# A graph network kernel on one Trainium2 core: the ramps of the code marks in PSUM as float32 instead of SBUF as bf16

## The chip, the cores and the metric

The program runs on one core of a Trainium2 chip. The metric is the device time of the kernel in microseconds, as the median of several runs; the profile is one further execution, recorded by the hardware profiler.

## The reference

Four graph layers run one after another on 3125 nodes of 128 features, joined by 53125 edges sorted by destination. Each is `x = x + layer(relu(layernorm(x)))`:

```python
edge_index = jnp.stack([src, dst])
h = jnp.maximum(_layernorm(x, axis=-1), 0.0)
x = x + _L0_gnn_ref(h, edge_attr_64, W1, b1, W2, b2, U1, c1, U2, c2, edge_index)   # MLP on [x[src], attr], segment_sum over dst
...
x = x + _L1_gnn_ref(h, edge_index, edge_weight, ...)    # GCN: degree-normalised h[row] summed over col
...
x = x + _L2_gnn_ref(h, edge_index, edge_type_20, ...)   # 3 hops: x[tail] * relation[type] summed over head
...
x = x + _L3_gnn_ref(h, edge_index, ...)                 # attention with 8 heads, softmax over edges of a node
```

All four need, for every edge, the row of one end node and a sum over the edges of the other.

## The kernel before, in words

The nodes lie in 25 windows of 125. Before the first layer, a stage called "places" sorts the 53125 edges by window, once by destination and once by source. An edge lies on one of 128 lanes and in one of 416 columns (`EJ`); each column is handled as one unit. The sorted order has 440 tiles (`T`) of 128 edges. The stage does three things of interest here, on different engines:

- **The rows of the edges** are written to their sorted places in a table in HBM, `dst_rows`. SyncE loads 8 columns of attributes at a time (L256), ScalarE adds the metadata and the place (L357, L358), and GpSimd issues one indirect DMA for each column (L333), 416 in all. GpSimd may start once the vector engine has worked out the places by destination (`placed`, L501). The two halves of a ring of 16 columns are reused as the scatters land.
- **The places** themselves come from VectorE: one-hot marks of the window (L458), a scan (L461), and 25 multiply-adds (L483) with a reduction (L486), first by destination and then by source.
- **The codes.** In the order by source, the metadata of the edges isn't scattered by DMA but by matmul. For each of the 416 columns, VectorE makes three marks in a slot of a ring of 8 slots (`spots`, in float16 in SBUF): a mark of the tile, 440 wide (L516), which compares a ramp over the tiles with one number per lane, and two marks of the lane, 128 wide each (L518), which compare a ramp over the lanes with one number per lane and multiply by another. The numbers come from `smallbuf`, which a copy fills for 8 columns at a time (L511). TensorE multiplies the marks into two banks of PSUM, 6 and 7, that collect over all columns (L392). The mark in slot `s` waits for the matmuls of the column 8 before (`spots_used`, L514).

The two ramps are `tiles_b` (128x440) and `iota_b` (128x128), bf16 in SBUF, made by GpSimd at the start (L310, L312). Banks 2 to 5 hold the sums of the counts (L380, L381), which VectorE reads at L469 and L478, ahead of the codes.

When all columns are marked, VectorE makes a few constants (L523 to L529), waits for the last matmul (`decoded_in`, L534), takes the codes apart (L535 to L543), and sends one line of picked numbers through a transpose (L399) to SBUF (L547). Then SyncE, which has loaded all attributes by then, writes that line to HBM (L285), waits for it, writes two tables of windows (L289), waits, and reads them back (L292), waits for the last scatters (L295), and is done. A barrier of all engines ends the stage (L78, L243). The first layer starts after it with a layer norm (L563).

The order within each engine is the order in which the code issues it; there is no planner. The lines that set it:

```python
dve.wait_ge(spots_used, c * RING + (s + 1))                    # L514
last.then_inc(spotted, 1)                                      # L520
pe.wait_ge(spotted, c * RING + (s + 1))                        # L389
last.then_inc(spots_used, 1)                                   # L394
sp.wait_ge(line_made, 1)                                       # L284
sp.wait_ge(scattered[h], 16 * n * CHUNKS)                      # L295
```

Of the kernel before, what the change touches and what calls it, by code (L numbers as in the profile page):

```python
# [9 lines left out]
ALU = mybir.AluOpType  # L10
# [3 lines left out]
P = 128  # L14
# [11 lines left out]
def program(nc, x_in, src, dst, attr, etype, eweight, W1, b1, W2, b2, U1, c1, U2, c2, gW, gb, bn_g, bn_b,  # L26
# [13 lines left out]
    T = -(-((E + NW * (P - 1)) // P) // PER_TURN) * PER_TURN  # L40
# [86 lines left out]
    with outer:  # L127
        PS = outer.enter_context(nc.psum_tensor("PS", [P, 8 * 512], F32))

        def bank(b, parts, cols, at=0):  # L130
            return PS[0:parts, b * 512 + at:b * 512 + at + cols]
# [46 lines left out]
        with stage("places") as (sb, sem):  # L178
# [35 lines left out]
            smallbuf = sb("smallbuf", [P, RING, 4])  # L214
            placebuf = sb("placebuf", [P, RING], I32)
            tiles_b = sb("tiles_b", [P, T], BF16)
            zeros_b = zeros[:, :].bitcast(BF16)[:, 0:T]
            iota_b = sb("iota_b", [P, P], BF16)
# [24 lines left out]
            with nc.Block() as block:  # L243
# [159 lines left out]
                def _(dve):  # L403
                    link = Chain(dve, dve_link)
                    v = nc.vector
# [32 lines left out]
                    for k in range(2):  # L438
# [18 lines left out]
                        for w in range(NW):  # L457
                            last = v.tensor_scalar(onehot[:, w, :], hi_b[:, :], wcol[:, w:w + 1], None, ALU.is_equal)  # L458
# [22 lines left out]
                        for j in ((slice(0, FIRST * RING), slice(FIRST * RING, EJ)) if k == 0 else (slice(0, EJ),)):  # L481
                            for w in range(NW):
                                last = v.scalar_tensor_tensor(out=cumw[:, w, j], in0=cumw[:, w, j], scalar=off[:, w:w + 1],  # L483
                                                              in1=onehot[:, w, j], op0=ALU.add, op1=ALU.mult)
# [13 lines left out]
                            else:  # L498
# [6 lines left out]
                        link(v.tensor_reduce(wval[:, :], wcmp[:, :, :], AX.X, ALU.add))  # L505
                        v.tensor_scalar(wvali[:, k, :], wval[:, :], float(NW - 1), float(PITCH), ALU.min,
                                        ALU.mult).then_inc(wins, 1)
                    dve.sem_inc(spots_used, LAG)
                    with dve.Fori(0, CHUNKS) as c:
                        for h, (lo_, n) in enumerate(HALF):  # L510
                            v.tensor_copy(smallbuf[:, lo_:lo_ + n, :], codes[:, bass.ds(c * RING + lo_, n), :]).then_inc(codes_in, 1)  # L511
                            dve.wait_ge(codes_in, c * 2 + (h + 1))
                            for s in range(lo_, lo_ + n):
                                dve.wait_ge(spots_used, c * RING + (s + 1))  # L514
                                spot = spots[:, s % SLOTS, :]
                                v.tensor_scalar(spot[:, 0:T], tiles_b[:, :], smallbuf[:, s, 0:1], None, ALU.is_equal)  # L516
                                for i in range(2):
                                    last = v.tensor_scalar(spot[:, T + i * P:T + (i + 1) * P], iota_b[:, :], smallbuf[:, s, 1:2],  # L518
                                                           smallbuf[:, s, 2 + i:3 + i], ALU.is_equal, ALU.mult)
                                last.then_inc(spotted, 1)  # L520

# [1158 lines left out]
        def add_rows(w, rows, _):  # L1680
            return nc.vector.tensor_tensor(X[:, w, :], X[:, w, :], rows, ALU.add)  # L1681
# [27 lines left out]
```

## Time and profile before

| | us |
|---|---|
| median of 3 runs (lowest to highest) | 4508.06 (4507.22 to 4513.14) |
| the profiled execution's own time | 4514.2 |
| span in its profile | 4512.5 |
| busy in the span: PE, DVE, POOL, ACT | 3358.7, 3325.1, 2969.7, 1315.7 |
| mean granted TensorE clock | 0.771 |

The span runs from the first to the last instruction. Busy shares are means over all stages; the stage "places" takes up the first seventh of the span. In the profile, PE is TensorE's matmul and PEld its weight load, DVE is VectorE, ACT is ScalarE, POOL is GpSimd, SP is SyncE, and SPq or DVEq is that engine's instruction queue.

### The profile page before, as it was taken

The page shows a single profiled execution, that of the slowest core. Times are in us where ns is not written, and L with a number is a line of the kernel's source. Part 1 is how long each engine was busy: PE and PEld are TensorE (multiplying, and loading weights), DVE is VectorE, ACT ScalarE, POOL GpSimd, SP SyncE. Part 2 cuts the span into 40 slices and gives each one's busy share as a digit, 9 for nine tenths or more (in the row PEclk, how much of TensorE's full clock was granted, in tenths as well). Part 3 has the DMA queues.
Part 4 walks back from the last instruction along what each step waited for, and adds up shares of the span by engine and source line. Part 5 has one row for each costly group of instructions (what it writes and reads, how often), then busy time and mean ns, then how long its engine had stood idle before and what let it go on. Part 6 is the DMA issues. An engine that isn't in the chain of part 4 may idle for free. (4 is left out here: it accounts for less than half of the span.)

```text
span 4512.5 us, 126264 instructions
## 1 busy us (share of the span) xinstructions
PE 3358.7 (74%) x30703; PEld 2776.8 (62%) x30748; DVE 3325.1 (74%) x11460; ACT 1315.7 (29%) x6420; POOL 2969.7 (66%) x3315
## 2 busy tenths in 40 slices
PE   0377118888858888539998799969999488887786
PEld 0011006666645555439998799959998267776776
DVE  9999215445457777689998899979998666666666
ACT  0000004344324444212222322222222222222664
POOL 2777747777627777427776577747777277775654
PEclk9999657777675555569999899979999655555888
DMA  6111113333412222301123111121112355555332
GB/s 187 48 52 51 51 48 84 79 81 80 65 30 52 52 52 52 50 29 52 52 52 49 52 52 52 52 48 52 52 52 51 73 152 153 153 153 115 102 95 74
DMA packets 310291, 325.17 MB, mean 72 GB/s; under 512 B 112561, under 2 KB 255074, under 8 KB 310092
## 3 DMA queue, kind: packets, MB, share of 16 engines
q0 software_dynamic: 98496, 203.54, 19.3%
q1 hardware_dynamic: 211721, 120.77, 9.9%
q8 instruction: 31, 0.51, 0.0%
q14 instruction: 43, 0.35, 0.0%
HBM read 252.62 MB, written 71.46 MB: 72 GB/s over the span
## 5 line engine op out<-in xcount | busy, mean ns | idle before, releaser
L830 POOL DMA_INDIRECT hop_gbuf<-table,hop_slot x1122 | 1083.4, 966 | 511.6 <-issue 302.6
L830 POOL DMA_INDIRECT layer_gbuf<-table,layer_slot x880 | 836.9, 951 | 400.8 <-issue 201.5
L1037 PE MATMUL PS<-held,hop_nodes 125*128 125x128 bf16 x14850 | 930.7, 220 | 0.5 <-DVE hop_nodes L1226 0.5
L1037 PEld LDWEIGHTS PS<-held,hop_nodes 125*128 125x128 bf16 x14850 | 882.7, 98 | 10.0 <-DVE hop_nodes L1226 1.7
L1288 DVE TENSOR_TENSOR acc<-PS,acc 125x129 f32 (+3 forms) x2640 | 646.3, 284 | 273.4 <-issue 155.3
L830 POOL DMA_INDIRECT scores_gbuf<-tab_kv,scores_slot x440 | 433.6, 985 | 209.5 <-issue 120.4
L333 POOL DMA_INDIRECT dst_rows<-places_rowbuf,places_placebuf x416 | 423.0, 1017 | 207.8 <-issue 129.9
L918 ACT COPY hop_lt<-PS 96x256 bf16<-96x256 bf16 x660 | 242.8, 368 | 1034.7 <-PE PS L1054 990.4
L1112 PE MATMUL PS<-hop_hm,hop_S 128*125 128x129 f32 x2640 | 450.1, 294 | 67.2 <-DVE acc L1288 60.0
L1112 PE MATMUL PS<-layer_hm,layer_S 128*125 128x130 f32 (+1 forms) x1760 | 439.4, 394 | 70.4 <-DVE acc L1288 42.0
L1226 DVE TENSOR_SCALAR hop_nodes<-lines,node_id 125x384 bf16 (+1 forms) x1650 | 461.3, 332 | 11.9 <-PE PS L1037 6.6
L1112 PEld LDWEIGHTS PS<-layer_hm,layer_S 128*125 128x125 f32 x1760 | 373.4, 281 | 94.9 <-issue 63.9
L1112 PEld LDWEIGHTS PS<-hop_hm,hop_S 128*125 128x125 f32 x2640 | 349.4, 192 | 88.4 <-DVE acc L1288 65.5
L1257 DVE TENSOR_TENSOR hop_hm<-PS,hop_gbuf 128x256 f32<-128x256 f32 x660 | 270.8, 410 | 56.0 <-issue 38.9
L392 PE MATMUL PS<-places_onehot 128*128 128x440 f16 x832 | 227.6, 357 | 78.2 <-DVE places_onehot L518 37.0
L1210 DVE TENSOR_TENSOR hop_S<-PS,hop_mslot 128x250 f32<-128x250 f32 x660 | 267.0, 405 | 14.0 <-ACT hop_mslot L911 14.0
L1248 DVE TENSOR_TENSOR layer_tmp<-PS,layer_gbuf 128x256 f32<-128x256 f32 x220 | 93.2, 424 | 217.3 <-DMA layer_gbuf<-table,layer_slot 196.5
L954 ACT ACTIVATE layer_hm<-layer_gbuf,layer_mslot 128x128 f32<-128x128 f32 x440 | 152.5, 393 | 329.4 <-DMA layer_gbuf<-table,layer_slot 286.9
L1079 PE MATMUL PS<-W1b,layer_lt 64*128 64x128 f32 x880 | 202.8, 364 | 55.4 <-DVE layer_tmp L1248 53.2
L1090 PE MATMUL PS<-QM,scores_lt 125*128 x1320 | 197.4, 295 | 58.2 <-DVE scores_tmp L1263 40.9
L1214 DVE TENSOR_TENSOR hop_toh<-PS,hop_mslot 128x192 bf16<-128x192 f32 x660 | 226.3, 343 | 0.0
L1112 PE MATMUL PS<-attend_hm,attend_S 128*125 128x136 f32 x880 | 195.2, 355 | 39.8 <-DVE acc L1288 31.2
(359 smaller groups left out, 6325.3 us busy)
## 6 DMA issues: line engine op xcount, KB each, us to landing
edge_v<-scores_gbuf SPq DMA_DIRECT2D x220, 128.0 KB, 1.8
attend_gbuf<-edge_v SPq DMA_DIRECT2D x220, 128.0 KB
hop_gbuf<-table,hop_slot POOLq DMA_INDIRECT x1122
dst_rows<-places_zeros SPq DMA_DIRECT2D x1, 14960.0 KB, 47.8
layer_rows<-dst_rows SPq DMA_DIRECT2D x220, 68.0 KB, 1.9
layer_gbuf<-table,layer_slot POOLq DMA_INDIRECT x880
places_rowbuf<-in_edge_attr_dram SPq DMA_DIRECT2D x51, 256.0 KB, 3.1
scores_gbuf<-tab_kv,scores_slot POOLq DMA_INDIRECT x440
```

The lines of the kernel that those rows point to most:

```text
L333: pool.indirect_dma_start(out=all_rows, in_=rowbuf[:, j, :], in_offset=None, out_offset=bass.IndirectOffsetOnAxis(ap=placebuf[:, j:j + 1], ...
L392: last = nc.tensor.matmul(bank(CODE_BANK[i], P, T), spot[:, T + i * P:T + (i + 1) * P], spot[:, 0:T], start=False, stop=False)
L830: pool.indirect_dma_start(out=gbuf[:, p, k, :], out_offset=None, in_=table, in_offset=bass.IndirectOffsetOnAxis(ap=slot[:, p, k:k + 1], ax ...
L918: act.copy(lt[0:parts, p % 2, :, :], turned_at(p, parts) if kind == "mlp" else turned_b(p, parts)).then_inc(turned_out, 1)
L1037: last = nc.tensor.matmul(local_at[:, b * P:(b + 1) * P], nodes[:, p, i, b * P:(b + 1) * P], held3[:, w0 + i, c, :], start=False, stop=(w0 ...
L1079: last = nc.tensor.matmul(mixed_at(p, P, D)[:, k, :], lhs[0:A, :], W1b[:, :], start=True, stop=True)
L1112: last = nc.tensor.matmul(summed_at(p, WIDTH)[:, k, :], S[:, p, k, :], rhs, start=True, stop=True)
L1210: last = v.tensor_tensor((Sb if kind == "score" else S)[:, p, :, :], ramp1[:, 0:WN].unsqueeze(1).broadcast_to([P, PART, WN]), (dmeta[:, ti ...
L1214: last = v.tensor_tensor(toh[:, p, :, :].rearrange("e k (c r) -> e k c r", c=3), ramp[:, 0:32].unsqueeze(1).unsqueeze(1).broadcast_to([P, ...
L1226: last = v.tensor_scalar(nodes[:, p, i, :], lines[:, bass.ds(g * (NL * P), NL * P)], node_id[:, w0 + i:w0 + i + 1], None, ALU.is_equal)
L1257: v.tensor_tensor(hm[:, p % MSGS, :, 0:D], mixed_at(p, P, D), gbuf[:, p, :, 0:D], ALU.mult).then_inc(used, 1)
L1288: v.tensor_tensor(a, summed_at(p, WIDTH)[:, k, :], a, ALU.add).then_inc(added, 1)
```

## The change

Ahead of the loop over the columns, VectorE copies the two ramps into banks 2 and 3 of PSUM as float32, each with a wait for its end. The marks of L516 and L518 read the ramps from there. The marks still go to SBUF as float16, and the numbers that they are compared with still come from SBUF.

```diff
+                    tile_ramp, lane_ramp = bank(2, P, T), bank(3, P, P)
+                    link(v.tensor_copy(tile_ramp, tiles_b[:, :]))
+                    link(v.tensor_copy(lane_ramp, iota_b[:, :]))
                     dve.sem_inc(spots_used, LAG)
                     with dve.Fori(0, CHUNKS) as c:
                         for h, (lo_, n) in enumerate(HALF):
...
-                                v.tensor_scalar(spot[:, 0:T], tiles_b[:, :], smallbuf[:, s, 0:1], None, ALU.is_equal)
+                                v.tensor_scalar(spot[:, 0:T], tile_ramp, smallbuf[:, s, 0:1], None, ALU.is_equal)
                                 for i in range(2):
-                                    last = v.tensor_scalar(spot[:, T + i * P:T + (i + 1) * P], iota_b[:, :], smallbuf[:, s, 1:2],
+                                    last = v.tensor_scalar(spot[:, T + i * P:T + (i + 1) * P], lane_ramp, smallbuf[:, s, 1:2],
                                                            smallbuf[:, s, 2 + i:3 + i], ALU.is_equal, ALU.mult)
                                 last.then_inc(spotted, 1)
```

## Rows read from the trace of the kernel before

**Rows 1.** Busy time by stretch: us, each engine's busy us (xinstructions), clock, DMA share, GB/s
```profile
200.00:300.00 100.00, 74.25 (x274) 15.45 (x274) 97.86 (x428) 2.85 (x18) 75.38 (x77) 1.00 0.19 50
...
500.00:600.00 100.00, 0.00 (x0) 0.00 (x0) 0.00 (x0) 3.17 (x20) 74.77 (x79) 0.50 0.20 53
```

**Rows 2.** Timeline at the stage's end (start us, us, engine, line), and the scatters' landing
```profile
632.92 0.97 POOL L333 DMA_INDIRECT dst_rows<-places_rowbuf,places_placebuf  x1 [0.30 <-issue]
641.42 3.49 DVE L563 TENSOR_REDUCE stat<-X 125x25 f32<-125x3200 f32 x1 [156.78 <-PEq L78]
...
DMA to landing us min/median/max: 2.2/2.2/12.2
```

**Rows 3.** SyncE's queue: an issue by the timeline, and its waits from 470 to 645
```profile
615.76 0.31 SPq L285 DMA_DIRECT2D ends_line<-places_line  x1
...
SPq L295 <- DMA dst_rows<-places_rowbuf,places_placebuf: 13.0, 1, 13.0
SPq L243 <- PEq L243: 5.2, 1, 5.2
```

**Rows 4.** Timeline of VectorE: the marks' first column, a later one, and what follows
```profile
169.41 0.34 DVE L516 TENSOR_SCALAR places_onehot<-places_tiles_b,places_smallbuf 128x440 f16<-128x440 bf16 x1
...
468.26 0.17 DVE L511 COPY places_smallbuf<-places_codes 128x32 f32 x1
...
468.55 0.33 DVE L516 TENSOR_SCALAR places_onehot<-places_tiles_b,places_smallbuf 128x440 f16<-128x440 bf16 x1
468.80 0.53 DVE L518 TENSOR_SCALAR places_onehot<-places_iota_b,places_smallbuf 128x128 f16<-128x128 bf16 x2
...
469.25 0.33 DVE L516 TENSOR_SCALAR places_onehot<-places_tiles_b,places_smallbuf 128x440 f16<-128x440 bf16 x1
...
474.13 0.22 DVE L523 CAST ones_b<-ones 128x128 bf16<-128x128 f32 x1
...
484.35 0.29 DVE L547 CAST places_line<-PS 66x128 f16<-66x128 f32 x1 [0.52 <-PE PS L399]
```

**Rows 5.** The marks by line: ns minimum/median/maximum, first and last start
```profile
L516 DVE TENSOR_SCALAR places_onehot<-places_tiles_b,places_smallbuf x416: 319/324/336, 169.4 to 473.4; 128x440 f16<-128x440 bf16 x139
...
L518 DVE TENSOR_SCALAR places_onehot<-places_iota_b,places_smallbuf x832: 297/303/514, 169.7 to 473.9; 128x128 f16<-128x128 bf16 x167
```

**Rows 6.** Other VectorE groups by shape: count, busy us, mean ns, idle before
```profile
L535 DVE COPY places_cum<-PS 128x440 f32<-128x440 f32 x1 | 0.6, 618 | 0.0
...
L547 DVE CAST places_line<-PS 66x128 f16<-66x128 f32 x1 | 0.3, 287 | 0.5 <-PE PS L399 0.5
...
L538 DVE TENSOR_SCALAR places_cum<-places_cum 128x440 f32<-128x440 f32 x1 | 0.4, 391 | 0.0
...
L526 DVE TENSOR_SCALAR lane_diag<-ident,lane 128x128 bf16<-128x128 f32 x1 | 0.3, 276 | 0.0
...
L525 DVE TENSOR_SCALAR ident<-ident 128x128 bf16<-128x128 f32 x1 | 0.2, 216 | 0.0
...
L1234 DVE TENSOR_SCALAR_CACHE_REDUCE layer_below<-PS,layer_mslot 128x128 f32<-128x128 f32 x440 | 134.9, 344 | 0.0
```

**Rows 7.** Timeline of VectorE: runs of instructions with no wait between them
```profile
53.80 4.99 DVE L483 SCALAR_TENSOR_TENSOR places_cum<-places_cum,places_small,places_onehot 128x64 f32<-128x64 f32 x25
...
63.01 12.49 DVE L483 SCALAR_TENSOR_TENSOR places_cum<-places_cum,places_small,places_onehot 128x352 f32<-128x352 f32 x25 [0.16 <-DVE places_place L496]
...
3551.09 0.55 DVE L1645 TENSOR_TENSOR aux<-PS,qkvb 125x384 f32<-125x384 f32 x1
3551.56 0.55 DVE L1645 TENSOR_TENSOR qkv_spare<-PS,qkvb 125x384 f32<-125x384 f32 x1
```

**Rows 8.** The scatters as a group, first from 170 to 474, then from 490 to 630
```profile
L333 POOL DMA_INDIRECT dst_rows<-places_rowbuf,places_placebuf x232 | 231.5, 998 | 73.6 <-issue 73.6
...
L333 POOL DMA_INDIRECT dst_rows<-places_rowbuf,places_placebuf x110 | 106.3, 966 | 35.0 <-issue 35.0
```

## The prediction

> **What bounds the kernel now.** The change sits in one stage, so I read that stage and not the page's shares. First the busy time by stretch [rows 1]: while the codes are marked, VectorE is busy 97.86 of 100 us; from 500 to 600 us it does nothing, and GpSimd is busy 74.77 us, as before. So after the marks the stage waits for GpSimd's scatters alone. The timeline at the end [rows 2] gives the chain: the last of the 416 scatters is issued at 632.92, takes 0.97, and lands 2.2 later, at 636.1. SyncE's waits [rows 3] fit: it waited 13.0 us for the scatters, that is from 623.1 to 636.1, then 5.2 for the others at the barrier, and VectorE starts the next stage at 641.42. What has to be seen is the slack of the marks. VectorE's first mark starts at 169.41, its last is over by 474.13, and the line for SyncE is made at 484.64 [rows 4]. SyncE could not take it up before 615.76, as it was still loading attributes; from that issue to 623.1 its three writes and reads took 7.3 us [rows 3]. The line may therefore be made as late as 636.1 - 7.4 = 628.7 (7.3 and 0.1 to wake up) before anybody waits for it: 144 us of slack. The 416 columns take 304.7 us; with 144 more they could take 449, or 1.08 us for each column in place of 0.73. The question is whether the marks cost more than that.
>
> **What the marks cost now.** The medians are 324 ns for the 440-wide mark and 303 for the 128-wide ones [rows 5], but neighbours overlap: a pair of lane marks takes 0.53, so the second starts 0.227 after the first, and the columns start 0.70 apart [rows 4]. I write each mark as a stream and a fixed part. At four elements a cycle of 0.96 GHz (0.26 ns each) 440 elements are 0.115 and 128 are 0.033. That rate is my reading, an estimate from the rows: a 440-wide float32 TENSOR_SCALAR takes 391 ns [rows 6], and the bf16 one is shorter though it has a scalar to fetch. The fixed parts come out as 0.324 - 0.115 = 0.209 with one scalar per lane, and 0.303 - 0.033 = 0.270 with two. The rows without a scalar agree: 216 ns for a 128-wide TENSOR_SCALAR, and 276 with one scalar, so a scalar costs 60 ns [rows 6]; the base is 0.15. About 0.08 of every instruction lies under its neighbour (0.303 - 0.227). So a column is 0.324 + 2 x 0.303 - 3 x 0.08 = 0.69, and eight of them with the copy that fills the small buffer (0.29 from its start to the next mark [rows 4]) are 5.81; 52 such groups are 302, against 304.7 measured.
>
> **The marks after.** What does a float32 source in PSUM give? The copy of 440 from PSUM took 618 ns, where the 440 from SBUF took 391 [rows 6]: 618 is 440 x 1.04 = 458 and 160 fixed, one element a cycle. A cast from PSUM to float16, our very output type, took 287 for 128 elements, 133 and 154 [rows 6], so a 16-bit output does not help. A TENSOR_SCALAR from PSUM with one scalar from SBUF took 344 for 128: 133, 150 and 60 for the scalar [rows 6]; the scalar costs as much beside PSUM as beside SBUF. And the overlap stays: L1645 reads 384 elements of PSUM in 0.55 and its next starts 0.47 later [rows 7]. Hence:
> - the tile mark: 0.458 + 0.210 = 0.668, start to start 0.588 (now 0.245)
> - a lane mark: 0.133 + 0.270 = 0.403, start to start 0.323 (now 0.223)
> - a column: 0.588 + 2 x 0.323 = 1.234 (now 0.69)
> - eight columns and the copy: 9.87 + 0.29 = 10.16; 52 of them: 528.4 us, against 304.7.
>
> That the fixed part adds to the stream and doesn't vanish under it is read from L483, with one scalar: 4.99 for 25 of 64 elements, 12.49 for 25 of 352 [rows 7]. That is 0.200 and 0.500 each; the difference, 0.300, is 288 x 1.04.
>
> Bounds for what no row shows, a short mark with two scalars from PSUM: from below, 0.263, if a longer stream covers one scalar (133 and the 0.13 that L483 keeps); from above 0.403, no overlap, with the tile mark at 0.668. The loop is then 479 or 628 us. I take 0.323, since the scalar's 60 ns and the 80 ns of overlap show in every row with or without PSUM.
>
> The Trainium skill has a rule that speaks further against the change. Its page VectorE: DVE Perf Modes, in the section on the TRN2 errata, gives a fixed part of 58 cycles for SBUF sources and 120 for PSUM sources; 62 cycles more on 1248 marks would, as an estimate, be 81 us on top. The rows disagree: 618 less 458 leaves 160 ns from PSUM, 391 less 229 leaves 162 from SBUF [rows 6].
>
> **The rest, term by term.** The two ramp copies: by the 618 of a 440-wide and the 287 of a 128-wide instruction with PSUM on one side [rows 6], and about 0.03 for each wait, 0.97 us; they stand in front of the first mark, which moves from 169.41 to 170.4. Nobody waits on their semaphore but VectorE. TensorE: 274 matmuls took 74.25 in 100 us at the granted clock of 1.00, 2.4 GHz [rows 1], 0.27 each, two for a column; if the thinner work let the clock fall to the lower level, 1.2 GHz, they would be 1.1 at most, still under 1.23, so it costs nothing while the marks are the slower side. Its banks 6 and 7 aren't those of the ramps. GpSimd, ScalarE and SyncE's loads depend on no mark. After the marks, the tail to the line is 484.64 - 474.13 = 10.5, chained, unchanged.
>
> The sum: 170.4 + 528.4 = 698.8, line at 709.3, SyncE done at 709.3 + 7.4 = 716.7 (the scatters landed long before), and the next stage at 716.7 + 5.3 = 722.0, against 641.4. That is 80.6 us more. On the profiled execution that makes 4514.2 + 80.6 = 4594.8; the median of the runs is 6.1 lower, so I forecast 4508.06 + 80.6 = 4588.7. The later stages have the same work and should be only shifted.
>
> **The rivals.**
> - *GpSimd is set free (faster).* The scatters took 998 ns on average beside the marks and 966 without [rows 8]: 232 x 32 ns = 7.4 us. If marks from PSUM leave it alone and the marks still end in time, the stage ends 7.4 earlier: 4500.7. The Trainium skill (SBUF — State Buffer, section SBUF: two separate sides) tells of such a lock: VectorE in a 2-port mode keeps GpSimd from writing descriptors. By that rule the mechanism is real, and the trace agrees in sign with 32 ns on each. But the decision lies in the marks: the line must be made by about 621, the loop in 440 us, 1.02 for a column. The streams alone are 696 x 1.04 = 0.725; the three fixed parts would have to be 0.10 each, and 0.13 is the least that a row with one scalar shows. Chance 0.02.
> - *The marks stay as fast (no change).* If the change did nothing for the mode, or the loop fits in the slack of 449 us: 4508. Against it stand 618 and 287 [rows 6]. Chance 0.02.
> - *A loop between the lower bound and mine.* If the second scalar hides: 49 us less, 4539. Chance 0.06.
> - *No overlap, or a longer start from PSUM.* 103 us over my loop if nothing overlaps (0.668 + 2 x 0.403 for a column, 628 us with the copies; 4688), or the 81 of the page's figure. L1645 and the 618 speak against it. Chance 0.05.
> - *The forecast*, a stage that waits for the marks, with some 12 ns either way on each of 1248 marks (15 us): chance 0.85.
>
> **How the numbers follow.** Slower is the forecast and the third and fourth rival, 0.96; faster by over 0.2% (about 9 us, what a measurement of this kernel can tell from no change) is 0.01, as even the freed GpSimd gives only 7.4; within 0.2% is 0.03. The range takes the 15 us of the forecast's case, and reaches halfway to the two cases on its sides: 4560 to 4620.
>
> **What would show it.** In the profile after: the 440-wide mark near 668 ns and the 128-wide ones near 403; the last mark near 699; VectorE busy through 500 to 600; scatters at 966 ns throughout, landed by about 630; SyncE waiting for the line and no longer for the scatters; the first reduction of the next stage near 722. A loop under 449 us would make the forecast wrong, and so would marks of unchanged length, or a TensorE whose matmuls hold up the marks through the ring of 8 slots.

## The result and the profile after

The changed kernel takes 4579.71 us (median, 4576.27 to 4585.45) against 4508.06: 1.0156 times as long, with an interval of [1.0142, 1.017]. That is 71.7 us; forecast were 80.6, and 4588.7 with a range of 4560 to 4620. The profiled execution took 4580.91, its span is 4579.1.

The busy time by stretch of the kernel after, 500 to 700 us, where VectorE had nothing to do before [rows 1]:

```profile
500.00:600.00 100.00, 72.49 (x160) 10.36 (x158) 98.74 (x249) 3.17 (x20) 75.06 (x78) 1.00 0.20 53
600.00:700.00 100.00, 70.48 (x155) 10.25 (x154) 98.45 (x253) 0.32 (x2) 19.56 (x21) 1.00 0.03 10
```

VectorE, the third engine, is now busy for 98 of 100 us up to 700, while GpSimd, the fifth, runs out of scatters: 19.56. The two have changed places. The marks by line in the kernel after (minimum/median/maximum), and the group of the scatters beside them, from 171 to 620:

```profile
L519 DVE TENSOR_SCALAR places_onehot<-PS,places_smallbuf x416: 655/665/677, 170.3 to 693.5; 128x440 f16<-128x440 f32 x139
...
L521 DVE TENSOR_SCALAR places_onehot<-PS,places_smallbuf x832: 389/399/405, 170.9 to 694.4; 128x128 f16<-128x128 f32 x167
...
L333 POOL DMA_INDIRECT dst_rows<-places_rowbuf,places_placebuf x351 | 339.2, 966 | 111.4 <-issue 111.4
```

324 ns have become 665 and 303 have become 399 [rows 5]. The scatters are at 966 ns all the time; beside the marks of before they took 998 [rows 8]. The timeline shows the ends of the marks and of the stage, to be read beside [rows 2, 4]:

```profile
691.02 0.67 DVE L519 TENSOR_SCALAR places_onehot<-PS,places_smallbuf 128x440 f16<-128x440 f32 x1
...
691.60 0.72 DVE L521 TENSOR_SCALAR places_onehot<-PS,places_smallbuf 128x128 f16<-128x128 f32 x2
...
692.24 0.66 DVE L519 TENSOR_SCALAR places_onehot<-PS,places_smallbuf 128x440 f16<-128x440 f32 x1
...
694.68 0.21 DVE L526 CAST ones_b<-ones 128x128 bf16<-128x128 f32 x1
...
704.42 0.28 DVE L550 CAST places_line<-PS 66x128 f16<-66x128 f32 x1 [0.52 <-PE PS L399]
704.74 0.31 SPq L285 DMA_DIRECT2D ends_line<-places_line  x1
706.07 0.69 SPq L289 DMA_DIRECT2D win_tab<-places_wvali  x2
...
711.40 3.49 DVE L566 TENSOR_REDUCE stat<-X 125x25 f32<-125x3200 f32 x1 [6.69 <-PEq L78]
```

The columns start 1.22 us apart; the marks end at 694.68 and no longer at 474.13; SyncE writes the line at once when it is made; the next stage starts at 711.40 and not at 641.42, 70.0 us later. The waits of SyncE's queue from 470 to 730, by what it waited for, say who is late:

```profile
SPq L285 <- DVE places_line L550: 97.2, 1, 97.2
SPq L243 <- DMA off_s<-win_tab: 1.9, 1, 1.9
...
SPq L289 <- DMA ends_line<-places_line: 0.9, 1, 0.9
```

The 13.0 us of waiting for scatters [rows 3] are gone, and 97.2 us of waiting for VectorE's line stand there. At the barrier (L243) the instruction queues of GpSimd and SyncE show who comes last. First the kernel before, then the one after; each line gives the duration in ns and, twice, the start in us:

```profile
L243 POOLq DRAIN  x1: 17909/17909/17909, 622.6 to 622.6; - x1
L243 SPq COMPARE_BRANCH  x1: 38/38/38, 635.3 to 635.3; - x1
...
L243 POOLq DRAIN  x1: 18502/18502/18502, 613.8 to 613.8; - x1
...
L243 SPq COMPARE_BRANCH  x1: 38/38/38, 710.3 to 710.3; - x1
```

GpSimd's DRAIN is the last thing its queue does ahead of the barrier. Before, it ended at 640.5, 5.2 us after SyncE was through; after, it ended at 632.3, and SyncE came last at 710.3. The rest of the program is only shifted: the hops' first marks start 68.1 us later (1995.0 to 2063.1), the query projections 69.4 (3550.6 to 3620.0), the span ends 66.6 later. That wandering by 3 us lies within what runs of one kernel differ by (4507.18 to 4513.14 before).

### The profile page after: what moved, and what is told of

Its sections match the earlier page's. It is cut to its first block and busy times, and to the rows that moved or that the text cites. A ratio compares the mean times of both kernels' runs of the same rounds, so it can differ in the third digit from the quotient of the medians.

```text
span 4579.1 us, 126266 instructions
## 1 busy us (share of the span) xinstructions
PE 3506.0 (77%) x30703; PEld 2779.4 (61%) x30748; DVE 3544.6 (77%) x11462; ACT 1316.8 (29%) x6420; POOL 2965.4 (65%) x3315
## 5 line engine op out<-in xcount | busy, mean ns | idle before, releaser
L1115 PE MATMUL PS<-hop_hm,hop_S 128*125 128x129 f32 x2640 | 450.2, 294 | 68.1 <-DVE acc L1291 61.5
L392 PE MATMUL PS<-places_onehot 128*128 128x440 f16 x832 | 380.3, 561 | 146.5 <-DVE places_onehot L521 146.5
L392 PEld LDWEIGHTS PS<-places_onehot 128*128 128x128 f16 x832 | 54.6, 110 | 472.2 <-DVE places_onehot L521 472.2
L521 DVE TENSOR_SCALAR places_onehot<-PS,places_smallbuf 128x128 f16<-128x128 f32 x832 | 298.2, 398 | 0.0
L519 DVE TENSOR_SCALAR places_onehot<-PS,places_smallbuf 128x440 f16<-128x440 f32 x416 | 276.6, 665 | 6.6
```

Source lines behind the costliest of these rows:

```text
L392: last = nc.tensor.matmul(bank(CODE_BANK[i], P, T), spot[:, T + i * P:T + (i + 1) * P], spot[:, 0:T], start=False, stop=False)
L519: v.tensor_scalar(spot[:, 0:T], tile_ramp, smallbuf[:, s, 0:1], None, ALU.is_equal)
L521: last = v.tensor_scalar(spot[:, T + i * P:T + (i + 1) * P], lane_ramp, smallbuf[:, s, 1:2], smallbuf[:, s, 2 + i:3 + i], ALU.is_equal, AL ...
L1115: last = nc.tensor.matmul(summed_at(p, WIDTH)[:, k, :], S[:, p, k, :], rhs, start=True, stop=True)
```

## The experiments

My theory: PSUM as float32 is read at one element a cycle, that alone makes the marks longer, and they cost time only from where their loop outgrows the slack beside the scatters (449 us). Rivals: the float32 type is the cost and not PSUM; there is no slack; or GpSimd's release is worth more or less than the 7.4 us worked out. All edits below are to the changed kernel. Where a ratio is given, it is to runs of the kernel before on the same chip; a time without one is a single run. Positions in the stage come from one profiled execution of each kernel.

**Float32 in SBUF.** The type changes, the memory doesn't.

```diff
-                    tile_ramp, lane_ramp = bank(2, P, T), bank(3, P, P)
+                    tile_ramp, lane_ramp = raw_tiles[:, :], iota[:, :]   # float32, in SBUF
                     link(v.tensor_copy(tile_ramp, tiles_b[:, :]))
-                    link(v.tensor_copy(lane_ramp, iota_b[:, :]))
```

> Both ramps as float32, but in SBUF. Theory (a source in PSUM streams one element a cycle, 1.04 ns; float32 in SBUF streams two): the 440-wide mark 0.229 + 0.21 = 439 ns, the lane mark 0.067 + 0.27 = 337 ns, a column 0.87 us, the loop about 380 us, inside the slack of 449, so the time is that of the kernel before within 3 us (4505 to 4511), and scatters beside the marks above 998 ns, as the marks hold the shared port longer. Rival (the float32 type by itself is what costs): marks of 665 and 399 ns as after the change, and 4580.

It took 4566.05 us, 1.0129 [1.0114, 1.0145]. Both had it wrong. Here are the marks' groups, VectorE by shape, and that of the scatters, from 175 to 620:

```profile
L521 DVE TENSOR_SCALAR places_onehot<-iota,places_smallbuf 128x128 f16<-128x128 f32 x832 | 245.1, 333 | 0.0
L519 DVE TENSOR_SCALAR places_onehot<-places_raw_tiles,places_smallbuf 128x440 f16<-128x440 f32 x416 | 189.6, 456 | 6.6
L514 DVE COPY places_smallbuf<-places_codes 128x32 f32 x52 | 19.6, 377 | 0.4 <-DVE places_raw_tiles L510 0.4
...
L334 POOL DMA_INDIRECT dst_rows<-places_rowbuf,places_placebuf x295 | 352.2, 1194 | 93.8 <-issue 85.0 <-ACT places_placebuf L359 5.2 <-DMA places_rowbuf<-in_edge_attr_dram 3.7
```

The marks are nearly as long as the theory said (456 and 333 for 439 and 337), so the type by itself is not what made them 665 and 399. The loop ended at 565.50, inside the slack. But the scatters took 1194 ns on average up to 620, nearly 200 more than beside the bf16 marks, and the stage's end is theirs: the next stage started at 700.18. In the other direction VectorE felt it too: its small copy took 377 ns instead of 168. So both kernels that are slower, this one and the changed one, are slower for opposite reasons, and "inside the slack" was no cover: the covering engine was itself slowed. My expectation had only said "above 998".

**Only the tile ramp, or only the lane ramp, in PSUM.**

```diff
-                    tile_ramp, lane_ramp = bank(2, P, T), bank(3, P, P)
+                    tile_ramp, lane_ramp = bank(2, P, T), iota_b[:, :]   # the other: tiles_b[:, :], bank(3, P, P)
```

> Only the 440-wide ramp in PSUM. Theory: a column is 0.58 + 2 x 0.227 = 1.035 us, the loop 447 us, the line for SyncE at about 628, just when it stops being late: the next stage starts at 636 to 642 (641.4 before), 4503 to 4510. Rival (each microsecond added to the marks counts, no slack): loop +142 us gives about 4508 + 142 x 70/220 = 4553.

> Only the 128-wide ramp in PSUM. Theory: a column is 0.245 + 2 x 0.32 = 0.885 us, the loop about 383 us, fully inside the slack; next stage at 637 to 641.4, time 4503 to 4511. Rival without slack: 4508 + 78 x 70/220 = 4533.

> The kernel with only the lane ramp in PSUM once more, now timed in rounds. If the scatters' 1013 ns beside a longer loop (384 us) are real, it is 3 to 9 us slower than the kernel before; if the first look was chance, it is within 2 us of it.

The tile ramp alone: 4497.11 us, 0.9983 [0.9974, 0.9993] of the kernel before. The loop ran from 170.22 to 615.95, 446 us, the line was made at 626.2 and the next stage started at 632.79. The loop is 141 us longer than before, two thirds of what the whole change adds to it, and that cost nothing: the slack is real, and the rival without slack (4553) is out. It even gained, as the scatters had gone to 967 ns, and came out under my expectation (4503 to 4510, next stage at 636 to 642). The slack is just used up here: SyncE was through at 631.6 and GpSimd's DRAIN at 631.9. The lane ramp alone: 4514.94 in a single run, and 4517.15 when repeated, 1.0015 [1.0006, 1.0025]. Here the marks are well inside the slack (over at 558.02 in the single run), and still it is slower: the scatters took 1013 ns, and the next stage started at 647.29 and 646.73 in the two. My expectation for the first run of it missed by 4 us; that for the repeat held.

**The ramps in PSUM as bf16**, two to a 32-bit word, so that the source stays 16 bits wide:

```diff
-                    tile_ramp, lane_ramp = bank(2, P, T), bank(3, P, P)
-                    link(v.tensor_copy(tile_ramp, tiles_b[:, :]))
-                    link(v.tensor_copy(lane_ramp, iota_b[:, :]))
+                    tile_words, lane_words = bank(2, P, T // 2), bank(3, P, P // 2)
+                    tile_ramp, lane_ramp = tile_words.bitcast(BF16), lane_words.bitcast(BF16)
+                    link(v.tensor_copy(tile_words, tiles_b[:, :].bitcast(F32)))
+                    link(v.tensor_copy(lane_words, iota_b[:, :].bitcast(F32)))
```

> The ramps in PSUM as bf16, two to a 32-bit word. Theory (16-bit data from PSUM can stream two elements a cycle, and doesn't use the port shared with GpSimd): marks of about 439 and 337 ns, loop about 378 us inside the slack, scatters at 966 ns beside the marks, next stage at about 634 instead of 641.4, time 4500 to 4502, some 7 us under the kernel before. Rival (any source in PSUM streams one a cycle): marks of 665 and 399 ns, loop 524, time 4580.

4498.16 us, 0.9985 [0.9976, 0.9994]. Its marks by shape, and the scatters from 175 to 470:

```profile
L522 DVE TENSOR_SCALAR places_onehot<-PS,places_smallbuf 128x128 f16<-128x128 bf16 x832 | 243.1, 332 | 0.0
L520 DVE TENSOR_SCALAR places_onehot<-PS,places_smallbuf 128x440 f16<-128x440 bf16 x416 | 181.4, 436 | 6.6
...
L333 POOL DMA_INDIRECT dst_rows<-places_rowbuf,places_placebuf x230 | 222.2, 966 | 73.0 <-issue 73.0
```

436 ns where float32 in PSUM took 665: 220 cycles of 1.04 ns and 0.207 fixed, so two elements a cycle. So PSUM by itself and float32 by itself each lengthen the tile mark by some 110 to 130 ns (324 to 436 and 456), and the two together by 341; only the two together take the loop past the slack. The marks stay as long as those of float32 in SBUF (436 and 332 beside 456 and 333), yet the scatters are at 966 and not at 1194: what holds GpSimd back hangs on where the ramps are read from, and not on how long the marks are. The next stage starts at 633.35. This version and the one with the tile ramp alone gain the same, 0.2%; both are faster than the two kernels of this study. The time is 2 us under what I had expected.

**Fewer columns marked**, from the float32 ramps in PSUM. These kernels leave the edges of the last chunks out of the order by source, and so leave out a part of the result:

```diff
-                    with dve.Fori(0, CHUNKS) as c:
+                    with dve.Fori(0, 20) as c:      # the other: 24; the same in TensorE's loop
```

> The changed kernel with the codes of only 20 of the 26 chunks of 16 columns marked and multiplied; the edges of the last six chunks are left out of the order by source. Theory (slack of the marks, GpSimd's lock): loop 20 x 20.17 = 403 us ends at 574, so the scatters set the end; with marks from PSUM they take 966 ns each, and the next stage starts at about 634, 7 us before the 641.4 of the kernel before: 4500 to 4503. Rival (the scatters' slowing comes from any work of VectorE, not from its mode): next stage at 640 to 642, 4505 to 4510.

> The changed kernel with 24 of the 26 chunks marked; the edges of the last two are left out of the order by source. Theory (past the slack each chunk costs its full 20.17 us): the next stage starts at 711.4 - 40.3 = 671, the time is 4580 - 40 = 4540. Rival (the end of the stage has other work that grows in, so the slope is less than one): 4550 or more.

With 20 of 26 chunks: 4501.0 us, 0.9983 [0.9974, 0.9992], next stage at 633.47 and scatters at 966. The freed GpSimd, alone, is worth 7.95 us at the stage's end, where 7.4 were worked out. With 24: 4539.88; next stage at 670.91, where 671 was expected. From 24 to 26 chunks the next stage moves by 40.5 us, two chunks of marks (2 x 20.17): past the slack each one counts in full.

**Which of the marks holds the scatters?** Float32 in SBUF for one ramp at a time. With the other in PSUM as float32:

```diff
-                    tile_ramp, lane_ramp = bank(2, P, T), bank(3, P, P)
+                    tile_ramp, lane_ramp = raw_tiles[:, :], bank(3, P, P)   # the other: bank(2, P, T), iota[:, :]
```

> The tile ramp as float32 in SBUF, the lane ramp as float32 in PSUM. Theory (a mark from SBUF holds GpSimd back for as long as it streams, so the long tile mark does most of it): mark 439 ns, a column 1.00 us, loop 432 us; scatters beside the marks clearly over the 1013 ns of the tile ramp in bf16 in SBUF with the lane ramp in PSUM, at 1080 to 1200; next stage at 665 to 695; 4530 to 4560. Rival (the short lane marks, back to back, do it): scatters at 966 to 1013 and 4500 to 4515.

> The tile ramp as float32 in PSUM, the lane ramp as float32 in SBUF. Theory (the length of the stream decides): lane marks stream for 0.067, no longer than the tile mark of the kernel before (0.115), so scatters stay under 1000 ns; a column is 0.58 + 2 x 0.257 = 1.094 us, loop 472 us, so the marks set the end: last mark at 642, next stage at 659, 4522 to 4527. Rival (lane marks back to back hold GpSimd): scatters over 1100 ns, next stage at 690 or later, over 4550.

With the tile ramp float32 in SBUF: 4523.3 us, 1.0026 [1.0015, 1.0037], scatters at 1030 ns, next stage at 652.90: less than expected and more than the rival. With the lane ramp so: 4531.4, 1.0048 [1.0031, 1.0065], scatters at 972, marks ending at 645.48, next stage at 662.33; the scatters are as the theory said, the time is 4 us above its span, since the lane marks took 361 ns on average instead of 337 (their median is 337) and the loop ended 3 us late. Neither explains the 1194, so two more, with the other ramp as bf16 in SBUF:

```diff
-                    tile_ramp, lane_ramp = bank(2, P, T), bank(3, P, P)
+                    tile_ramp, lane_ramp = raw_tiles[:, :], iota_b[:, :]    # the other: tiles_b[:, :], iota[:, :]
```

> Tile ramp as float32, lane ramp as bf16, both in SBUF. Theory (the long tile mark is what the 1227 ns of both in float32 came from, and it needs all marks to be from SBUF): scatters beside the marks at 1100 to 1230 ns, loop about 350 us, next stage at 670 to 700. Rival (both ramps must be float32): scatters at 998 to 1050 and the next stage at 641 to 655.

> Tile ramp as bf16, lane ramp as float32, both in SBUF. Theory (the long tile mark decides): scatters beside the marks at 990 to 1030 ns, as in the kernel before, next stage at 640 to 648. Rival (the lane marks' length decides once the tile mark is from SBUF too): over 1100 ns and the next stage past 660.

4555.26 and 4521.66 us; next stage at 685.15 and 653.51. The first lies in what the theory expected; the second lies outside it (scatters at 1042 for 990 to 1030, next stage at 653.51 for 640 to 648), though nearer to it than to the rival's 1100 and more. The groups of the scatters from 175 to 440, tile ramp as float32 first:

```profile
L334 POOL DMA_INDIRECT dst_rows<-places_rowbuf,places_placebuf x177 | 210.8, 1191 | 56.2 <-issue 48.6 <-ACT places_placebuf L359 4.9 <-DMA places_rowbuf<-in_edge_attr_dram 2.7
...
L333 POOL DMA_INDIRECT dst_rows<-places_rowbuf,places_placebuf x196 | 204.2, 1042 | 62.6 <-issue 58.1 <-ACT places_placebuf L358 3.0 <-DMA places_rowbuf<-in_edge_attr_dram 1.5
```

Mean of one scatter beside the marks, from 175 to 440 us, in ns (966 with VectorE idle [rows 8]):

| | lane ramp bf16, SBUF | float32, SBUF | float32, PSUM |
|---|---|---|---|
| tile ramp bf16, SBUF | 998 (before) | 1042 | 1013 |
| tile ramp float32, SBUF | 1191 | 1228 | 1030 |
| tile ramp float32, PSUM | 967 | 972 | 966 (after) |

The last row is the finding: with the 440-wide ramp in PSUM the scatters are free within 6 ns, whatever the lane marks do. That the long tile mark does most of it holds, with two additions: the lane marks behind it must come from SBUF too (1191 and 1228 against 1030), and beside a bf16 tile mark their own length or place adds 15 to 44 ns. How the lane marks make that difference wasn't settled; it isn't the share of time in which VectorE streams from SBUF, which is as high before (0.18 of 0.73 us, 25%) as with the tile ramp as float32 and the lanes in PSUM (0.23 of 1.00), and gives 998 there and 1030 here.

## Why the prediction was right, point by point

**The bound and the slack: right.** Scatters set the end before, the marks after. That there is slack is shown by the tile ramp alone (141 us more of marks, no loss), that it ends is shown by 24 and 26 chunks.

**The price of the marks: right.** Forecast 668 and 403 ns, measured 665 and 399; start to start 0.588 and 0.323, measured 0.58 and 0.32; a column 1.234 and 1.22; the loop 528.4, from 170.4, and 524.3, from 170.35. The short mark with two scalars from PSUM, for which no row stood, behaved like the long one, neither at its lower bound (0.263) nor at its upper. The 62 cycles more for a PSUM source that the prediction took from the Trainium skill (VectorE: DVE Perf Modes, the section on the TRN2 errata) did not show, and the measurement decides: the fixed part is 665 - 458 = 207 ns from PSUM, as the 209 from SBUF. By the Trainium skill, page VectorE: DVE Perf Modes, section The perf-mode tier table (Why PSUM operands drop a tier), a PSUM operand drops the mode, to one element a cycle for float32 and at most two otherwise. The 665 and 436 ns agree.

**The way out of the stage: the step that was mis-sized.** From the line to the next stage I had 7.4 and 5.3 us, 12.7; it took 6.7 (704.70 to 711.40). These are 6.0 of the 10.6 us by which the stage came out shorter than forecast; the loop is 4.1 and the tail 0.5 (10.0 instead of 10.5).

Most of the 6.0 is the barrier. I had priced it at the 5.3 us that followed the scatters' landing, as if any last arrival had to pay them. All but 0.9 of them were the end of GpSimd's DRAIN, which was over at 640.5 in the kernel before, 7.6 us after its last scatter had started. So it was in every kernel here, but for the one with the tile ramp alone (7.8). After the change it was over at 632.3, beside the marks, and the barrier took 1.1 us from SyncE's arrival (710.3 to 711.40). Wherever the scatters are last, SyncE waits the same 5.2 us at the barrier: with 20 chunks, with bf16 in PSUM, with float32 in SBUF.

The rest is SyncE's chain, 5.6 us (704.7 to 710.3) and not 7.4. I had taken its price from rows in which scatters were still in flight: its first issue to the second were 2.93 us apart there (615.76 to 618.69) and 1.33 after (704.74 to 706.07). With the tile ramp alone, where the scatters end just before the line, the waits of L289 and L243 are short as well (0.9 and 1.7). That scatters in flight slow these small transfers fits, but which part of the path does it was not tried.

The reading itself was off by a little, too. A landing is counted from the scatter's start, so the last one is at 635.1 and not at 636.1 (SyncE is through at 635.3). SyncE's wait of 13.0 us then began at 622.1, when it had issued its last read, and the 7.3 us put down to its chain end at no landing that a row shows. As GpSimd's DRAIN covers the end of SyncE's chain, the slack in the kernel before was larger than the 144 us worked out, by some 6 us: an estimate from 640.5 less SyncE's 5.6 us. And the 103 us of the fourth rival are 100 by its own terms (628 - 528); its 4688 is right. Halfway between the forecast and that rival is 4638, above the 4620 at which the range ends.

**The rival with GpSimd set free: real, but not in this result.** From the 32 ns on each scatter 7.4 us were worked out; 7.95 and 8.1 appear at the stage's end in the two kernels whose marks stay inside the slack with all ramps in PSUM. The rule in the Trainium skill (SBUF — State Buffer, SBUF: two separate sides) that VectorE in a 2-port mode locks GpSimd out of the port that writes descriptors would have reads from PSUM take the lock away. The table agrees where the tile ramp moves to PSUM (998 to 967, 1191 to 967, 1228 to 972) and where the lane ramp does beside a float32 tile ramp (1191 and 1228 to 1030), but not where the lane ramp does beside a bf16 one (998 to 1013). In the changed kernel the same release happens and buys nothing, since nobody waits for the scatters any more.

**The sum.** 80.6 forecast; 70.0 at the stage's start, 71.7 in the medians. The other 1 to 3 us come and go in later stages, as said.

## What to carry to other kernels

An engine that is off the path has a slack with an end: work it out before making its instructions longer, from the last wait that it feeds and not from its idle time. Here, reading the ramp of VectorE's longest instruction from PSUM took the scatters that GpSimd issues from 998 ns (1228 with float32 ramps in SBUF) to 967; done for the longest mark only, or with 16-bit data in PSUM, the price stayed inside the slack. Price a chain of small transfers from rows in which the same traffic runs beside it as will run after the change. And ask of a wait at a barrier whose end it is: it goes away when another engine comes last.

## What the runs showed that was not expected

- One step from bf16 to float32 in SBUF took a scatter from 998 to 1228 ns, though the marks grew only from 324 and 303 ns to 456 and 333. The time that I expected left room for a few ns more.
- Putting the lane marks' ramp in PSUM made the scatters slower (1013 against 998), though less of VectorE's work reads SBUF.
- With fewer matmuls in the same time (159 in 100 us instead of 274 [rows 1]) TensorE's granted clock stayed at 1.00, its 2.4 GHz level, until the marks were over, while its matmul records grew from 357 to 561 ns on average. Their ends are modelled, nobody waited for them, and the cause wasn't looked for.
